# Four graph layers on one core: two PSUM banks fewer for the mean layer's fetches, and VectorE's constants read from PSUM

## The edit

The fetches of all picks write the same two PSUM banks, where they took turns on two pairs of banks. Into the room that becomes free, and into a bank of the first layer's that is no longer needed after its 12th group, TensorE copies the constants (column numbers and node numbers, by a product with the identity). VectorE's comparisons of the mean layer read the constants there, and so do the first layer's one-hots from group 14 on. The other operand of each comparison stays in SBUF.

```diff
--- before.py
+++ after.py
@@ -303,8 +303,11 @@
         assert ASIDE <= WIDE - W and all(room_of(n) // 512 == (room_of(n) + WIDE - 1) // 512 for n in range(NT))
         qr_ps = [ps[:, 2048 + 1024 * k:2048 + 1024 * (k + 1)].rearrange("p (q s c) -> p q s c", q=2, s=4) for k in range(2)]
         assert QR <= P
-        picked_ps = [aux[:, 1024 * q:1024 * q + 256 * PICK].rearrange("p (k c) -> p k c", k=PICK)[:, :, 0:3 * D].rearrange("p k (a d) -> p k a d", a=3)
-                     for q in range(2)]
+        picked_ps = aux[:, 0:256 * PICK].rearrange("p (k c) -> p k c", k=PICK)[:, :, 0:3 * D].rearrange("p k (a d) -> p k a d", a=3)
+        assert 256 * PICK <= 1024
+        columns_ps = (ps[:, 2560:2560 + P], aux[:, 1024:1024 + P])
+        nodes_ps = aux[:, 1024 + P:1024 + P + NT]
+        OWN = WHOLE[0] + 2
         room = [ps[:, 2048 + 512 * k:2048 + 512 * (k + 1)] for k in range(4)]
 
         def tiles(x):
@@ -796,9 +799,9 @@
                 link(V.memset(carry_f[:], -BIG))
                 link(V.memset(carry_b[:], -BIG))
 
-            def onehots(g, b):
-
-                V.tensor_tensor(oh[:, b], iota_n[:].unsqueeze(1).broadcast_to([P, SG, P]), drel[:, g * SG:(g + 1) * SG].unsqueeze(2).broadcast_to([P, SG, P]),
+            def onehots(g, b, columns=iota_n):
+
+                V.tensor_tensor(oh[:, b], columns[:].unsqueeze(1).broadcast_to([P, SG, P]), drel[:, g * SG:(g + 1) * SG].unsqueeze(2).broadcast_to([P, SG, P]),
                                 ALU.is_equal).then_inc(s("oh"), 1)
 
             def onehots_T(k, g, b):
@@ -827,7 +830,9 @@
                 of_type0(0)
                 for g in range(G):
                     dve.wait_ge(s("used"), g + 1)
-                    onehots(g, g % 2)
+                    if g == OWN:
+                        dve.wait_ge(s("numbers"), 1)
+                    onehots(g, g % 2, columns_ps[0] if g >= OWN else iota_n)
                     if g + 1 < WHOLE[0]:
                         of_type0(g + 1)
 
@@ -838,26 +843,27 @@
                     m = TN // CH * q + c
                     dve.wait_ge(s("src_used"), m + 1)
                     V.tensor_tensor(src_oh[:, m % BINS, 0:ON_DVE, :], src_row[:, b].unsqueeze(1).broadcast_to([P, ON_DVE, PICK * P]),
-                                    iota_node[:, CH * c:CH * c + ON_DVE].unsqueeze(2).broadcast_to([P, ON_DVE, PICK * P]), ALU.is_equal).then_inc(s("src_oh"), 1)
+                                    nodes_ps[:, CH * c:CH * c + ON_DVE].unsqueeze(2).broadcast_to([P, ON_DVE, PICK * P]), ALU.is_equal).then_inc(s("src_oh"), 1)
                     dve.wait_ge(s("src_oh"), TN // CH * q + c + 1)
 
-            def picked(q, b):
+            def picked(q):
 
                 dve.wait_ge(s("src_used"), BINS + TN // CH * (q + 1))
                 first = ((q + 1) * 2 * SG + 2 * SG - PICK) % PLACES
-                V.tensor_reduce(got0[:, first:first + PICK, 0:D], picked_ps[b].rearrange("p k a d -> p k d a"), AX, ALU.add).then_inc(s("picked"), 1)
+                V.tensor_reduce(got0[:, first:first + PICK, 0:D], picked_ps.rearrange("p k a d -> p k d a"), AX, ALU.add).then_inc(s("picked"), 1)
 
             def mean_layer():
+                dve.wait_ge(s("numbers"), 2)
                 for i in range(G // 2):
                     q = i
                     if q < PICKS:
                         sources(q, q % 2)
                     dve.wait_ge(s("used"), G + 2 * i + 1)
-                    onehots(2 * i, 0)
+                    onehots(2 * i, 0, columns_ps[1])
                     if q < PICKS:
-                        picked(q, q % 2)
+                        picked(q)
                     dve.wait_ge(s("used"), G + 2 * i + 2)
-                    onehots(2 * i + 1, 1)
+                    onehots(2 * i + 1, 1, columns_ps[1])
 
             segment_bounds()
             dve.sem_inc(s("ohT"), 2)
@@ -1369,9 +1375,9 @@
                     last = T.matmul(acc[:, bass.ds(n[j] * D, D)], oh[:, b, j, :], rows_[:, j, :], start=False, stop=True, skip_group_check=True)
                 last.then_inc(s("used"), 1)
 
-            def pick(q, b):
-
-                pe.wait_ge(s("picked"), q + 1)
+            def pick(q):
+
+                pe.wait_ge(s("picked"), q + 2)
                 for c in range(TN // CH):
                     m = TN // CH * q + c
                     pe.wait_ge(s("src_oh"), m + 1)
@@ -1379,7 +1385,7 @@
                     for k in range(CH):
                         t = CH * c + k
                         for j in range(PICK):
-                            last = T.matmul(picked_ps[b][:, j], src_oh[:, m % BINS, k, j * P:(j + 1) * P], h_parts[:, :, t, :],
+                            last = T.matmul(picked_ps[:, j], src_oh[:, m % BINS, k, j * P:(j + 1) * P], h_parts[:, :, t, :],
                                             start=(t == 0 and j % 2 == 0), stop=(t == TN - 1), skip_group_check=True)
                     last.then_inc(s("src_used"), 1)
 
@@ -1388,9 +1394,12 @@
 
                 def step(g, b, left):
                     if l == 1 and g % 2 == 0 and g // 2 < PICKS:
-                        pick(g // 2, g // 2 % 2)
+                        pick(g // 2)
                     if l == 0 and g + 1 < WHOLE[0]:
                         typed0(g + 1)
+                    if l == 0 and g == WHOLE[0]:
+                        pe.wait_ge(s("ahead_read"), 4 * WHOLE[0] + 1)
+                        T.matmul(columns_ps[0], ident[:], iota_n[:], start=True, stop=True).then_inc(s("numbers"), 1)
                     n = slot_tiles(PE_, g)
                     place = slot_places(PE_, g)
                     pe.wait_ge(s("oh"), l * G + g + 1)
@@ -1497,6 +1506,8 @@
             pe.wait_ge(s("prep"), 3)
             node_products(aux, hT, pair("wr"))
             pe.wait_ge(s("qn"), 1)
+            T.matmul(columns_ps[1], ident[:], iota_n[:], start=True, stop=True)
+            T.matmul(nodes_ps, ident[:], iota_node[:], start=True, stop=True).then_inc(s("numbers"), 1)
             gathered_sums(1)
             node_transposes(u, *both("u", 1))
             node_products(acc, uT, pair("wl"))
```

## What the kernel has to compute

```python
h = relu(layernorm(x))
# first layer: a weight for each of 16 edge types
msg = sum_r (h[src] * (edge_type_16 == r)) @ W[r]
x = x + segment_sum(msg, dst)
h = relu(layernorm(x))
# mean layer
agg = segment_sum(h[src], dst); cnt = segment_sum(1, dst)
x = x + elu((agg / max(cnt, 1)) @ W_l.T + b_l + h @ W_r.T)
# then an edge network and an attention layer, each again a gather, work on edges, a segment sum
```

## The kernel as it stood

| | before |
|---|---|
| median of 3 runs | 2550.56 us (2541.68 to 2552.6) |
| profiled execution | 2553.81 us, span 2552.0 us |
| busy: TensorE, VectorE, ScalarE, GpSimd | 62%, 42%, 19%, 69% |
| chain that ended last | GpSimd 54%, issue 21%, VectorE 7%, TensorE 7% |
| the chain's first line | gathers (L591) 47% |
| gathers, L591 | 1061 of them 1055 ns each, 359 more 959 ns each |
| one-hots, L801 | 156, 1223 ns each |
| source comparisons, L840 | 110, 1756 ns each |

### Profiler output for the unedited kernel

How to read it: one execution, slowest core, us unless ns; L and a number is a source line. 1 busy time by engine, 2 the same in 40 slices (tenths; PEclk the granted TensorE clock), 3 DMA queues, 4 the chain that set the end, 5 groups by cost and what they waited for, 6 DMA issues and landing times.

```text
span 2552.0 us, 28036 instructions
## 1 busy us (share of the span) xinstructions
PE 1573.6 (62%) x8443; PEld 1381.4 (54%) x8443; DVE 1072.6 (42%) x2213; ACT 486.8 (19%) x1153; POOL 1751.8 (69%) x1677
## 2 busy tenths in 40 slices
PE   5763323232597788776777777777666554546664
PEld 2342323232486787775766677777534444445564
DVE  5573101010675566645222222222537643345487
ACT  3200000000195566611000000000222111001020
POOL 5487777777488888871777877777057777776720
PEclk8765555555587778766555555555658765656577
DMA  6432121212111111111322222222063222222210
GB/s 209 165 91 88 23 89 23 72 39 49 24 37 31 37 34 34 37 23 32 64 54 60 54 60 54 57 57 52 15 244 80 76 63 61 66 56 68 65 41 13
DMA packets 159863, 159.27 MB, mean 62 GB/s; under 512 B 108361, under 2 KB 111993, under 8 KB 158748
## 3 DMA queue, kind: packets, MB, share of 16 engines
q1 hardware_dynamic: 111372, 89.07, 12.2%
q0 software_dynamic: 48352, 68.42, 12.2%
HBM read 118.71 MB, written 46.06 MB: 65 GB/s over the span
## 4 chain that ended last, share of the span: by engine, by line
POOL 54%; issue 21%; DVE 7%; another core or an unknown queue 7%; PE 7%; DMA 2%; ACT 1%; SPq 1%; DVEq 1%; POOLq 0%; ACTq 0%
POOL flat L591 47%; POOL quiet L579 7%; DVE oh L1059 2%; PE ps L1357 2%; PE ps L1404 1%; DVE msg L1050 1%; PE ps L1592 1%; PE ps L1657 1%; DMA table<-flat 1%; PE ps L1369 1%; PE ps L1332 1%; DVE ohT L807 1%; DVEq L334 0%; DVE var L681 0%
## 5 line engine op out<-in xcount | busy, mean ns | idle before, releaser
L591 POOL DMA_INDIRECT flat<-table,flat x1061 | 1119.6, 1055 | 431.9 <-issue 300.0
L1404 PE MATMUL ps<-flat,oh 128*128 x1664 | 329.5, 380 | 421.2 <-DMA flat<-table,flat 327.9
L1404 PEld LDWEIGHTS ps<-flat,oh 128*128 128x128 f32 x1664 | 313.0, 290 | 448.0 <-issue 445.9
L801 DVE TENSOR_TENSOR oh<-iota_n,drel 128x1024 f32<-128x1024 f32 x156 | 190.6, 1223 | 735.8 <-issue 285.3
L591 POOL DMA_INDIRECT flat<-table,tile_idx x359 | 344.3, 959 | 153.2 <-issue 119.5
L1369 PE MATMUL ps<-msg,oh 128*128 128x64 f32 x832 | 188.7, 421 | 137.3 <-issue 70.2
L1369 PEld LDWEIGHTS ps<-msg,oh 128*128 128x128 f32 x832 | 179.8, 328 | 145.3 <-issue 145.3
L1382 PE MATMUL ps<-uvT,flat 128*128 128x192 bf16 x2200 | 224.3, 273 | 21.5 <-ACT flat L1207 17.3
L1382 PEld LDWEIGHTS ps<-uvT,flat 128*128 128x128 bf16 x2200 | 217.6, 111 | 27.6 <-issue 23.0
L579 POOL MEMSET quiet<- 128x1400 bf16 x168 | 215.6, 1283 | 0.0
L1592 PE MATMUL ps<-qn,ohT 128*128 x832 | 167.4, 358 | 67.1 <-issue 41.9
(11 more groups left out here) (321 smaller groups left out, 1467.5 us busy)
## 6 DMA issues: line engine op xcount, KB each, us to landing
table<-flat SPq DMA_DIRECT2D x52, 512.0 KB
drow<-slot_node SPq DMA_DIRECT2D x104, 256.0 KB
flat<-table,flat POOLq DMA_INDIRECT x1061
flat<-edge_attr_by_slot SPq DMA_DIRECT2D x52, 128.0 KB
edge_attr_padded<-edge_attr SPq DMA_DIRECT2D x1, 6250.0 KB
flat<-table,tile_idx POOLq DMA_INDIRECT x359
flat<-tile_source SPq DMA_DIRECT2D x22, 256.0 KB
edge_attr_by_slot<-flat SPq DMA_DIRECT2D x2, 2048.0 KB
```

The source lines that it names most:

```text
L591: nc.gpsimd.indirect_dma_start(dest(t % PLACES), None, table, at_).then_inc(tile_gat[k % TRING], 16)
L801: V.tensor_tensor(oh[:, b], iota_n[:].unsqueeze(1).broadcast_to([P, SG, P]), drel[:, g * SG:(g + 1) * SG].unsqueeze(2).broadcast_to([P, SG ...
L1404: last = T.matmul(acc[:, bass.ds(n[j] * pitch + shift, width)], oh[:, b % 2, j, :], got[:, bass.ds(place[j], width)], start=False, stop=Tr ...
```

## Measured

New time over old: 1.0167, so slower.

The kernel became slower: 2592.12 us median against 2550.42, ratio 1.0167, 95% interval 1.0129 to 1.0205. The profiled execution took 2593.06 us, its span 2591.3.

What follows compares the result with a forecast made beforehand. The prediction took GpSimd's gathers to bound the mean layer: 64 us of stretch there and perhaps 2 in the first layer, against added matmuls under 2 and possible TensorE losses; it took 58 off, to 2492 us, range 2476 to 2536.

Steps and rivals of the forecast that it cites:

- A gain of 58 us: Whole kernel: total taken off for the change, giving 2492 us; faster was given 0.87.
- a comparison of two SBUF operands keeps GpSimd out until it ends: Mean layer: VectorE's two-operand SBUF reads stretch gathers from 0.95 to 1.49 us, each starting 1.79 after the last.
- The stretch that was to go: Mean layer: pairs of groups fall from 19.2 to 16.3 us, 2.9 a pair, 64 us over 22 pairs.
- The step that failed: Mean layer: TensorE's loop, 14.78 us early on, stays under 16.3, so GpSimd should still set the pace.
- GpSimd set the pace of the kernel before: Mean layer: the chain of waits runs through GpSimd's gathers from 680 to 1150 us, memsets 19.23 us apart.
- a loop of some 19 us if TensorE's lower clock persisted: Later mean layer: TensorE's loop stays near 19 us, only some 15 us are gained, the whole 2532 us.
- The rival that was named: Mean layer: TensorE's loop alone sets 19.2 us, gathers wait for ring places; 2549 us; same was given 0.09.
- The 15 us at the layer's end: End of mean layer: the wait for late gathers goes, some 15 us, even with TensorE's loop near 19.
- The first layer was to give 2 us: First layer: one comparison falls on eight gathers, so the lost stretch gives perhaps 2 us.
- The second fetch bank cost nothing: Fetches: giving it up costs nothing, as sums ahead of a fetch already wait for VectorE's one-hots.

## Review

### Why the prediction was wrong

A gain of 58 us was forecast; the kernel became 42 us slower by the medians (2592.12 against 2550.42). The main cause: once VectorE's comparisons read a constant from PSUM, GpSimd's gathers in the mean layer run in dense rows of eight (0.95 us each with 0.30 between them), and beside such a row TensorE's instructions and signals come late, so that GpSimd then waits for TensorE to free places in the ring of gathered rows. Spacing those gathers by a memset of 0.46 us after every second one, with nothing else of the change touched, brought the kernel from 1.0167 to 0.9946 of the time before; leaving the gathers out brought the pairs of groups, from VectorE's reduction of one fetch to the next, from 20.4 to 13.97 us in the mean.

- That a comparison of two SBUF operands keeps GpSimd out until it ends, and one with a PSUM operand doesn't, was right: gathers beside the source comparisons went from 1.49 to 0.95 us, while the comparison itself kept its time (1756 and 1752 ns). The Trainium skill, SBUF — State Buffer, section "SBUF: two separate sides", has the two engines' shared port pair as an exclusive lock for a whole instruction, with two SBUF inputs of VectorE only against a GpSimd operation that reads SBUF. The trace agrees: the gathers, which read their indices there, start one comparison apart (1.79 us), and GpSimd's memset, which only writes, took 1.28 us beside comparisons of either kind (at 830.98 us before, at 1038.14 after).
- The stretch that was to go, 2.9 us a pair or 64 us over 22 pairs, went: the mean layer's 303 gathers took 290.7 us instead of 361.7. But 114.7 us of waits for places came in, where the kernel before had none, and from the layer's first gather to its last it took 521.2 us instead of 483.6.
- The step that failed is that TensorE, whose loop had run at 14.78 us, would keep up with gathers without stretch, so that GpSimd would go on setting the pace at 16.3 us a pair. The overlap of TensorE's work with dense gathers was put at no cost. Without gathers the rate is right (13.97 and 14.14 us with either kind of constants, none over 16.2), but not beside dense ones: in the changed kernel the first pair after the first fetch, with one gather in it, took 15.7 us, the next, with eight, 19.7, and the other nineteen, with twelve each, 20.0 to 21.6. The first fetch, beside the gathers that fill the ring, was reduced 39.7 us after VectorE's first comparison instead of 15.7.
- That GpSimd set the pace of the kernel before was half right. It waited for no place there, and the layer ended 15.9 us after its last gather. But less work for GpSimd alone gained nothing: with the memset between pairs taken out of the kernel before, 1.55 us less a pair, the time was the same (ratio 0.9997, 0.9972 to 1.0022), and GpSimd waited 40.2 us for places instead.
- The prediction allowed for a loop of some 19 us if TensorE's lower clock persisted. The clock is not the reason: after the change a pair at a granted clock of 0.93 took 20.0 us, and without gathers one at 0.79 took 16.2. The rows of these two (stretch, us, TensorE's busy us, granted clock, DMA share, GB/s), from the changed kernel and from the changed kernel without the mean layer's gathers:

```profile
764.50:784.50 20.00, 14.58 (x148) 0.93 0.16 34
...
825.10:841.30 16.20, 15.60 (x134) 0.79 0.06 18
```

- The sign was in the trace before. Where VectorE was silent for 25 us, waiting for a fetch, and the gathers ran dense, TensorE's matmuls of a fetch already came four and two at a time, 1.4 us apart, and the reduction behind them came 37 us after the one before it. The fetches still had four banks there, and VectorE read no constant from PSUM. The timeline of the kernel before:

```profile
811.60 0.49 PE L1382 MATMUL ps<-uvT,flat 128*128 128x192 bf16 x4 [0.94 <-issue]
...
813.05 0.33 PE L1382 MATMUL ps<-uvT,flat 128*128 128x192 bf16 x2 [0.96 <-issue]
...
819.41 0.94 POOL L591 DMA_INDIRECT flat<-table,flat  x1 [0.30 <-issue]
...
828.07 0.96 DVE L848 TENSOR_REDUCE flat<-ps 128x256 f32<-128x768 f32 x1 [24.77 <-issue]
```

The rate of one pair early in the layer was taken for the engine's own, and this stretch, with gathers at 0.94 us, for a disturbance.

- The rival that was named, TensorE's loop alone sets 19.2 us and the gathers only wait for places, had the wait right and the price wrong: it had no cost for the denser gathers, and the pairs went to 20.4 us. The 15 us at the layer's end, which were to be gained even with TensorE's loop near 19 us, didn't come that way: TensorE's last sums still wait for the last gather, and end 15.9 us after it as before.
- The first layer was to give 2 us. To the end of its sums the profiled executions took 641 to 648 us in five kernels with the change and 647 to 654 in three without, so the gain is some 7 us by the means (644.3 and 651.3), though the two ranges touch.
- The second fetch bank cost nothing, as forecast: with two banks and the mean layer's constants back in SBUF the time was that of the kernel before (ratio 0.9976, 0.9940 to 1.0013), and so was the mean layer (515.1 and 516.0 us).

What stays open: what TensorE and the gathers share. It isn't bytes, since gathers of a quarter of the bytes left the pairs at 21.0 us. Whether it is the rows, the signals of landed gathers or the supply of TensorE's instructions, no run here shows (the 16 KB transfers on the queue that the profile calls "instruction" took no longer in the mean layer, 0.96 us in the median before and after); and in these stretches the records of TensorE's matmuls run ahead of its signals, so that the moment of its work is known less well than elsewhere.

### What to carry to other kernels

Before the stretch of an instruction on the chain of waits is counted as gain, look for what the other engines' loop would run at if this engine were faster, and take that rate from a stretch in which the faster state already stands beside it. Where indirect gathers run beside TensorE, the spacing of the gathers is part of the tuning: a lock that looks like waste can be what spaces them, and when it is taken away a short break has to be put in its place. Here the break of 0.46 us after every second gather made GpSimd's own pair 18.98 us long, and no run shows whether a shorter one would do. Leaving one engine's work out of the kernel for one run tells the other engines' own loop at once.

### What was not expected of the hardware

- Dense gathers from GpSimd (one per 1.25 us) slow TensorE without any wait that the profile shows between them: its instructions came in groups of one to five, 0.7 or 1.4 us apart, in one pair until 1.7 us after the last gather, and a fetch of 100 matmuls that is issued in 8.5 us alone was signalled up to 24 us after its last matmul was recorded (705 and 729 us).
- Late in the mean layer of the kernel before, from 870 us on, the signal of a fetch came only when the gathers broke off: every reduction began 1.1 to 1.3 us after the last gather of its pair had been issued, and 2.7 to 4.1 us after the last recorded matmul of its fetch, though GpSimd waited for no place there. Earlier, at 728.93 and 743.71 us, it began beside running gathers, 0.65 us after that matmul, and with the gathers left out of the kernel 0.04 us after it.
